# Query chunks outermost in both attentions, with the work behind attention run chunk by chunk inside it

### Which function is being tuned?

```python
# x: (2048, 128) float32; _layernorm has no weights
x = x + 0.5 * L0_ffn(_layernorm(x))   # 8 experts, probabilities over 0.3 are counted
x = x + L0_attn(_layernorm(x))        # 16 heads of 8, q and k normalised, times qk_scale
x = x + 0.5 * L0_ffn(_layernorm(x))
x = x + 0.5 * L1_ffn(_layernorm(x))   # shared expert + 32 routed experts
x = x + L1_attn(_layernorm(x))        # 16 heads of 8, rotary positions
x = x + 0.5 * L1_ffn(_layernorm(x))

# attention, both layers (b = 1, t = 2048)
attn = softmax(q @ k.T)               # per head, over all 2048 keys
out = (attn @ v).reshape(b, t, d) @ Wout + bout

# L1_ffn: 4 groups of 8 are selected, then 4 of the 32 experts; capacity 320 rows
shared = (silu(xf @ sg) * (xf @ su)) @ sd
flat_e = top_idx.reshape(-1)
pos = cumsum(onehot(flat_e), axis=0) - 1   # arrival position of a token at its expert
keep = pos < capacity
h = silu(buf @ wg) * (buf @ wu); out_e = h @ wd
return shared + sum over 4 of gate * out_e[flat_e, pos]
```

### Which lines change?

Attention now has the query chunk outermost and the four groups of heads inside, so a chunk's output is complete after 4 of the 16 iterations (64 key tiles). From the second chunk on, TensorE's key-tile loop calls `beside`, which issues at fixed key tiles the output projection, the transposes, the small feed-forward's products (first attention only), the logits and the counting matmuls of the chunk before, all in one bank of their own (SIDE); the accumulator has one bank instead of two. VectorE does the chunk's residual, norms, softmax of the gates and its routing between the evictions of two iterations, with the inverse square roots computed on VectorE; `route` works on four tiles and is called four times instead of two. The counting matmuls are issued 6 key tiles behind the logits. GpSimd scatters a chunk's rows, 16 indirect DMAs, as soon as the chunk's slots are there. After the last iteration the same steps follow for the last chunk alone. The values are written once in the layout that the products read, for all heads, and the experts' weight ring, the shared expert's weights and some scratch tiles have memory of their own; their first loads are no longer held back by a norm.

```diff
-ACC = 6
+ACC, SIDE = 6, 7
+PERIOD = QUADS * NT
...
                 for j in range(NT * TOPK):
-                    if j == NT * TOPK // 2:
-                        pool.wait_ge(s.slots, 2)
+                    if j % (TPC * TOPK) == 0:
+                        pool.wait_ge(DS.slots, j // (TPC * TOPK) + (1 if i == 3 else NCH + 1))
...
+            def inverse_root(y, v):
+
+                h, w = ROOT[:, 0, :].bitcast(I32), ROOT[:, 1, :]
+                link(nc.vector.tensor_scalar(h, v.bitcast(I32), 1, None, ALU.logical_shift_right))
+                link(nc.vector.tensor_scalar(y.bitcast(I32), h, -1.0, 1597463007.0, ALU.mult, ALU.add))
+                for _ in range(3):
+                    link(nc.vector.tensor_tensor(w, y, y, ALU.mult))
+                    link(nc.vector.scalar_tensor_tensor(out=w, in0=w, scalar=-0.5, in1=v, op0=ALU.mult, op1=ALU.mult))
+                    link(nc.vector.scalar_tensor_tensor(out=y, in0=w, scalar=1.5, in1=y, op0=ALU.add, op1=ALU.mult))
+
+            def chunk_norm(c, dst, done):
+
+                ts_ = slice(TPC * c, TPC * c + TPC)
+                for t in range(TPC * c, TPC * c + TPC):
+                    last = nc.vector.bn_stats(st[:, t, :], X[:, t, :])
+                link(last)
+                for t in range(TPC * c, TPC * c + TPC):
+                    last = nc.vector.bn_aggr(mv[:, t, :], st[:, t, :])
+                link(last)
+                link(nc.vector.tensor_scalar(sm[:, 0, ts_], mv[:, ts_, 1], LN_EPS, None, ALU.add))
+                inverse_root(sm[:, 2, ts_], sm[:, 0, ts_])
+                for t in range(TPC):
+                    tt = TPC * c + t
+                    last = nc.vector.tensor_scalar(dst[:, t, :], X[:, tt, :], mv[:, tt, 0:1], sm[:, 2, tt:tt + 1],
+                                                   ALU.subtract, ALU.mult)
+                last.then_inc(done, 1)
...
                 for it in range(ITERS):
-                    step(it)
-                nc.vector.tensor_copy(km[:, 7:8], AT[:, ITERS - 1, 0:1]).then_inc(s.heads_done, 1)
-                for c in range(NCH):
-                    dve.wait_ge(s.values, NCH + c + 1)
-                    last = nc.vector.tensor_tensor(X[:, TPC * c:TPC * c + TPC, :], X[:, TPC * c:TPC * c + TPC, :],
-                                                   PS[:, c, :].rearrange("p (t d) -> p t d", t=TPC), ALU.add)
-                link(last)
-                nc.vector.tensor_copy(km[:, 6:7], X[:, 0, 0:1]).then_inc(s_x_ready, 1)
+                    evict(it)
+                    c, q = it // QUADS - 1, it % QUADS
+                    if it == QUADS - 1:
+                        route_setup()
+                    if it % QUADS == QUADS - 1:
+                        after_attention(i, it // QUADS)
+                        if rope:
+                            before_routing(i, it // QUADS)
+                    elif c >= 0 and q == 0:
+                        if rope:
+                            turn_and_route(i, c)
+                        else:
+                            second_ffn(i, c)
+                            before_routing(i, c)
+                    elif c >= 0 and q == 1 and not rope:
+                        turn_and_route(i, c)
+                if not rope:
+                    second_ffn(i, NCH - 1)
+                    before_routing(i, NCH - 1)
+                turn_and_route(i, NCH - 1)
+
...
+            def after_attention(i, c):
...
+                dve.wait_ge(DS.out_projected, done + c + 1)
+                link(nc.vector.tensor_tensor(xc, xc, PS[:, SIDE, :].rearrange("p (t d) -> p t d", t=TPC), ALU.add))
+                if i == 1:
+                    chunk_norm(c, XNC, SF.normed)
...
+            def second_ffn(i, c):
...
+                dve.wait_ge(SF.in_psum, c + 1)
+                nc.vector.tensor_copy(XNT[:, c * CH:c * CH + CH], PS[:, SIDE, :]).then_inc(SF.turned, 1)
...
+            def before_routing(i, c):
+
+                ts_ = slice(TPC * c, TPC * c + TPC)
+                chunk_norm(c, XN[:, ts_, :], DS.normed)
...
+            def turn_and_route(i, c):
+
+                done = NCH if i == 4 else 0
+                dve.wait_ge(DS.in_psum, done + c + 1)
+                nc.vector.tensor_copy(XNT[:, c * CH:c * CH + CH], PS[:, SIDE, :]).then_inc(DS.turned, 1)
+                route(i, c)
+
...
+            def route(i, c):
...
+                dve.wait_ge(DS.logits, done + c + 1)
...
+                                            AX.X, ALU.add).then_inc(DS.members, 1)
...
+                dve.wait_ge(DS.counted, done + c + 1)
...
+                nc.vector.tensor_copy(srow[:, tk], slotf[:, tk]).then_inc(DS.slots, 1)
...
+                dve.wait_ge(DS.slots, had + NCH)
...
+                    c, m = n // (2 * PERIOD) - 1, n % (2 * PERIOD) // 2
+                    if not rope and c >= 0 and n % 2 and m == 24:
+                        gate_exps(c)
+                if not rope:
+                    gate_exps(NCH - 1)
+
+            def gate_exps(c):
+
+                act.wait_ge(FS.shifted, c + 2)
+                nc.scalar.activation(FF[:, 1, :], FF[:, 0, :], ACT.Exp).then_inc(FS.exps, 1)
 
...
                 def weigh(m):
 
                     it, kt = m // NT, m % NT
                     if kt == 0:
-                        pe.wait_ge(s.v_ready, it + 1)
+                        pe.wait_ge(s.acc_free, it + 1)
                     for j in range(4):
-                        last = nc.tensor.matmul(PS[32 * j:32 * j + VW, ACC + it % 2, :], VQ[:, it % 2, kt, j, :],
+                        last = nc.tensor.matmul(PS[32 * j:32 * j + VW, ACC, :], VQ[:, kt, 4 * (it % QUADS) + j, :],
                                                 PR[:, (2 * m + j // 2) % PRING, CH * (j % 2):CH * (j % 2) + CH],
...
+                def out_projection(c, t):
+
+                    if t == 0:
+                        pe.wait_ge(s.out_steps, 3 * QUADS * (c + 1))
+                        if c:
+                            pe.wait_ge(d.slots, done + c)
+                    for q in range(QUADS):
...
+                def ffn_turn(c):
+                    pe.wait_ge(SF.normed, c + 1)
+                    for t in range(TPC):
+                        last = nc.tensor.transpose(PS[:, SIDE, P * t:P * t + P], XNC[:, t, :], ident)
...
+                def turn(c):
+                    pe.wait_ge(d.normed, done + c + 1)
...
+                def beside(c, k):
+
+                    if k in (6, 8, 10, 12):
+                        out_projection(c, (k - 6) // 2)
+                    if rope:
+                        if k == 18:
+                            turn(c)
+                        elif k == 24:
+                            logits(c)
+                        elif k == 30:
+                            counts(c)
+                    else:
+                        if k == 17:
+                            ffn_turn(c)
+                        elif k == 22:
+                            ffn_gates(c)
+                        elif k in (25, 28):
+                            ffn_products(c, (k - 25) // 3)
+                        elif k == 34:
+                            turn(c)
+                        elif k == 39:
+                            logits(c)
+                        elif k == 45:
+                            counts(c)
+
                 with pe.If(bound_is_large(pe, s)):
...
-                        if n % (STEPS * NCH) == 0:
-                            pe.wait_ge(LQ[n // (STEPS * NCH)], loaded)
                         scores(n)
                     if m:
                         weigh(m - 1)
+                    if m >= PERIOD:
+                        beside(m // PERIOD - 1, m % PERIOD)
...
-                    if t % TPC == TPC - 1:
-                        last.then_inc(s.values, 1)
+                for k in range(PERIOD):
+                    beside(NCH - 1, k)
```

More of the change, by code:

```diff
@@ L71 @@
 GT = 2
+NORMS = (0, 1, 4)
 FAR = float(2 * ROWS)
@@ L270, in build @@
         FS = sems("f", "gates shifted exps products banks_free")
+        DS = sems("d", "out_projected normed in_psum turned logits members counted slots")
+        SF = sems("sf", "normed in_psum turned")
+        HS = sems("sh", "hidden silu down added")
         AS = {i: sems(f"a{i}", "projected squared banks_free squares head_sums roots spread unit high "
-                    "inverse rest parts values scores exps v_ready out_ready heads_done middle "
-                    "flag flag_row max_scores maxima maxima_in_qt out_steps")
+                    "inverse rest parts values scores exps v_ready out_ready middle "
+                    "flag flag_row max_scores maxima maxima_in_qt out_steps acc_free")
               for i in (1, 4)}
-        MS = {i: sems(f"m{i}", "shared_weights logits squares l2_norms rows_taken members counted summed "
-                    "shifted exps slots shared_hidden shared_silu shared_down shared_added "
+        MS = {i: sems(f"m{i}", "rows_taken summed "
+                    "shifted exps "
```

(170 more changed lines are left out.)

269 lines of the change are left out of this document (113 added, 156 removed).

### What does the profiler show before the change?

The page is one execution under the profiler, slowest core; times in us unless marked ns, Lnnn a source line. Parts: engine busy times, 40 slices in busy tenths (PEclk is TensorE's granted clock), DMA queues, the critical chain, the costliest instruction groups (busy, mean ns, idle before and its releaser), DMA issues.

```text
span 1857.0 us, 23017 instructions
## 1 busy us (share of the span) xinstructions
PE 1382.6 (74%) x8556; PEld 524.6 (28%) x8556; DVE 593.1 (32%) x1564; ACT 1110.0 (60%) x1424; POOL 312.2 (17%) x326
## 2 busy tenths in 40 slices
PE   5649999999999632698815699999999983348881
PEld 4301111111114411566613111111111142236661
DVE  5712121221212770233367021121212237113334
ACT  2449999999996200122203699999999950102220
POOL 0000000000000057355500000000000003735552
PEclk8879999999999656899958799999999995669996
DMA  6480000000000101245333700000000001114543
GB/s 238 128 217 1 1 1 1 1 1 1 1 1 1 43 34 38 80 132 145 96 137 85 192 1 1 1 1 1 1 1 1 1 10 53 45 47 137 137 131 122
DMA packets 100457, 105.15 MB, mean 57 GB/s; under 512 B 13753, under 2 KB 84999, under 8 KB 100112
## 3 DMA queue, kind: packets, MB, share of 16 engines
q1 hardware_dynamic: 89840, 88.51, 16.9%
q0 software_dynamic: 10240, 13.31, 2.1%
q10 hardware_dynamic: 288, 2.10, 0.3%
HBM read 65.74 MB, written 44.11 MB: 59 GB/s over the span
## 4 chain that ended last, share of the span: by engine, by line
ACT 51%; PE 18%; issue 10%; DVE 8%; DMA 5%; another core or an unknown queue 4%; SPq 3%; POOL 0%; POOLq 0%; DVEq 0%; ACTq 0%
ACT RB L1061 50%; PE PS L1365 5%; PE PS L1377 4%; DMA RB<-expert_rows 3%; DVE X L929 2%; PE PS L1300 2%; PE PS L1157 1%; PE PS L1354 1%; DVE X L580 1%; SPq L338 1%; DVE st L536 1%; DMA Qt<-q_parts 1%; PE PS L1326 1%; PE PS L1337 1%
## 5 line engine op out<-in xcount | busy, mean ns | idle before, releaser
L1061 ACT ACTIVATE RB<-PS 128x1024 f32<-128x1024 f32 x1024 | 939.4, 1809 | 52.5 <-PE PS L1238 52.4
L1249 PE MATMUL PS<-RB,XNT 128*9 128x512 f32 x4096 | 538.0, 598 | 1.1 <-ACT RB L1061 1.1
L1238 PE MATMUL PS<-Qt,Kt 50*128 50x512 bf16 x2048 | 401.5, 390 | 115.2 <-issue 41.5
L492 POOL DMA_INDIRECT expert_rows<-RA,gsl x128 | 126.4, 987 | 1327.7 <-DVE gsl L845 1289.3
L1238 PEld LDWEIGHTS PS<-Qt,Kt 50*128 50x128 bf16 x2048 | 97.7, 93 | 703.8 <-ACT RB L1061 660.5
L741 DVE COPY RA<-PS 128x512 f32<-128x512 f32 x32 | 22.1, 691 | 804.1 <-PE PS L1249 804.1
L501 POOL DMA_INDIRECT weighted_terms<-RB,DI x192 | 182.9, 952 | 188.8 <-issue 120.5
L1076 ACT ACTIVATE RB<-PS 128x320 f32<-128x320 f32 x128 | 56.0, 437 | 239.2 <-PE PS L1365 151.2
L1365 PE MATMUL PS<-RB 128*128 128x320 f32 x512 | 163.2, 464 | 0.5 <-DVE RB L908 0.3
L747 DVE RECIPROCAL XNT<-XNT 128x512 f32<-128x512 f32 x32 | 107.1, 3348 | 0.1
L1365 PEld LDWEIGHTS PS<-RB 128*128 128x128 f32 x512 | 95.9, 197 | 38.9 <-issue 5.4
(11 more groups left out here) (203 smaller groups left out, 877.1 us busy)
## 6 DMA issues: line engine op xcount, KB each, us to landing
RB<-expert_rows SPq DMA_DIRECT2D x64, 204.0 KB
RB<-in_L_ffn_wg_dram SPq DMA_DIRECT2D x64, 128.0 KB
RB<-in_L_ffn_wu_dram SPq DMA_DIRECT2D x64, 128.0 KB
RB<-in_L_ffn_wd_dram SPq DMA_DIRECT2D x64, 128.0 KB
RB<-weighted_terms SPq DMA_DIRECT2D x16, 512.0 KB, 7.0
expert_rows<-Z SPq DMA_DIRECT2D x1, 6528.0 KB, 20.0
Qt<-q_parts SPq DMA_DIRECT2D x32, 200.0 KB
Kt<-k_parts SPq DMA_DIRECT2D x32, 192.0 KB
```

The source lines that it names most:

```text
L492: nc.gpsimd.indirect_dma_start(XD, bass.IndirectOffsetOnAxis(srow[:, j:j + 1], 0), XNW[:, j // TOPK, :], None, bounds_check=ROWS - 1, oob_ ...
L1061: nc.scalar.activation(PR[:, n % PRING, :], PS[:, slot:slot + 2, :].rearrange("p a b -> p (a b)"), ACT.Exp).then_inc(s.exps, 1)
L1238: last = nc.tensor.matmul(PS[:, 2 * (n % RSLOT) + side, :], Kt[r0:r0 + Q_ROWS, pair, P * kt:P * kt + P], Qt[r0:r0 + Q_ROWS, it, p, :], sta ...
L1249: last = nc.tensor.matmul(PS[32 * j:32 * j + VW, ACC + it % 2, :], VQ[:, it % 2, kt, j, :], PR[:, (2 * m + j // 2) % PRING, CH * (j % 2):C ...
```

### How long did it take before?

| | before |
| --- | --- |
| time, median of 3 runs | 1855.21 us (1854.85 to 1860.68) |
| time of the profiled execution | 1858.84 us |
| its span in the profile | 1857.0 us |
| TensorE busy | 1382.6 us (74%) |
| ScalarE busy | 1110.0 us (60%) |
| VectorE busy | 593.1 us (32%) |
| GpSimd busy | 312.2 us (17%) |

### What happened to the run time?

The edit saved 4.5% of the run time.

The changed kernel takes 1771.42 us (median of 9 runs, 1766.11 to 1778.57) against 1855.76 us (10 runs) for the kernel before in the same measurements: a ratio of 0.9547, with a 95% interval of 0.9526 to 0.9568. It is faster, by 84 us, where 1694 us and a gain of 161 us had been forecast; 1771 lies above the range.

What follows compares the result with a forecast made beforehand. The prediction took ScalarE's exponentials to bound the attention stages and a chain of dependent steps to fill the stretches behind them. From 1855 us it took 181 saved and added 20 given back: 1694 us, between 1650 and 1765.

Steps and rivals of the forecast that it cites:

- What bounds the attention: In the attention stages ScalarE is the bound: 469 of 470.5 us are exponentials; TensorE shows 433 us, VectorE 84.
- What leaves the path behind the attentions: Between attention and first expert, 80 us in place of 174.7 and about 63 in place of 149: 181 us saved.
- TensorE's and VectorE's pieces ahead of the scores: In both attentions, TensorE's side pieces sometimes precede scores and VectorE's work may delay the accumulator's eviction: 20 us given back.
- The step that failed: Beside the exponentials, little hold-up expected from scatter bursts of 20 us, as the old scatter ran about 50 us before VectorE's wait.
- the rival: Six scatters beside exponentials each hold engines 20 us and 8.5 more: 171 us, about 1885 with doubled stalls; slower: chance 0.03.

### Why was the prediction wrong?

**The main cause of the measured outcome.** The change removed 176 us of serial work behind the two attentions and gave 102 us back inside them, about 77 us of it because GpSimd issued the sixteen indirect DMAs of a chunk (its scatters) back to back, 1.27 us apart, beside the exponentials, and TensorE's signals to ScalarE then came late. The kernel took 1771.4 us where 1694 had been forecast. With nothing changed but a wait that spaces them by two key tiles (3.67 us), the kernel took 1701.4 us (0.9142 of the kernel before, 0.9126 to 0.9159), and the two attentions went from 525.6 and 519.3 us to 486.5 and 482.4.

**What bounds the attention: right.** The exponentials were said to be the bound, with room for more work on TensorE and VectorE. With the side work in them and all scatters put behind them, the attentions took 487 and 483 us against 473 and 469 before, while TensorE's busy time rose from 433 to 454 us in the first and VectorE's from 84 to 165 us.

**What leaves the path behind the attentions: right.** The forecast was 80 us in place of 175 after the first attention and 63 in place of 149 after the second, 181 us saved. Measured between the last exponential and the first expert: 83.6 in place of 176.7 and 67.7 in place of 151.0, which is 176.4 us.

**TensorE's and VectorE's pieces ahead of the scores: right in kind, somewhat low.** They were put at 20 us for both attentions. With the scatters spaced, the attentions are 13.2 us each longer than before, 26 us together; by the starts of the exponentials, in the first attention 2.5 us of a chunk go to the four pieces of the output projection and 3.4 us to an eviction that stands behind VectorE's norm.

**The step that failed** is the sentence that "little" of the scatters' hold-up was to be expected from runs of sixteen scatters, 20 us each: it put the wait for hand-overs beside the exponentials at nothing. The forecast had named the rival: in the old trace VectorE waited 37.2 us for nothing visible while the scatters ran, and the same could strike beside the exponentials. It was set aside because the old run of 64 scatters had gone on for about 50 us when that wait began. That read a wait's beginning as the beginning of the disturbance, and one stretch's delay as a property of the scatters. The same old trace has two earlier waits of ScalarE, in the shared expert, for products of TensorE that, counted in their order, had ended at 698.9 and 701.2 us:

```profile
706.24 0.60 ACT L1071 ACTIVATE RA<-PS 128x512 f32<-128x512 f32 x1 [7.81 <-issue]
717.43 0.60 ACT L1071 ACTIVATE RA<-PS 128x512 f32<-128x512 f32 x1 [10.59 <-remote]
```

The first late signal there is recorded at 697.8 us (by 0.67 us), 32 us after the first scatter at 666.1 and only 10 us after TensorE had begun the shared expert's long run of products at 687.8. The signals that VectorE awaited are recorded at 755.9 and 756.1, for products that had ended at 703.0 and 719.2. In the new kernel ScalarE's first late start came 10 us after the first scatter, and the loss returned in each of the six chunks whose scatters run beside the exponentials, 12.4 to 13.6 us. The price of the rival, 20 us and 8.5 us more per chunk, was too high by a factor of two; its term in the sum, none, was too low by 77 us. With 77 us in it the sum would have been 1694 + 77 = 1771 us. That this meets the measured 1771 so closely is in part luck: 17 us were gained in the start, the experts and the end, which had no term, against 5 us less saved behind the attentions and 6 us more lost to the pieces.

**What the hold-up consists of.** In one chunk ScalarE waited 1.53, 0.39, 4.62 and 3.75 us for TensorE's signal (one came 7.7 us after the profile has the scores done), and then TensorE ran at half clock (granted 0.50) for 7 us more, its eight products at 1.89 us in place of 1.05. It isn't the amount of data: sixteen plain DMAs of the same rows, issued by SyncE at 0.48 us each in the same place, left the attentions at 487.0 and 482.4 us. Nor do the scattered rows themselves pile up: the packets of the first and of the last of the sixteen scatters began 1.7 and 1.5 us after the issue. It isn't a fixed price for a scatter either: at one per 1.83 us, still all sixteen in a row, the attentions lasted 487.4 and 482.5 us, and the whole 1698.6 us in one run; in two runs of eight at 1.27 us they lasted 510.9 and 509.0 us, the whole 1752.6. The lateness builds up over four to eight scatters and outlasts the last one: TensorE's last late signal came about 2.6 us after the start of the last scatter in runs of eight, about 3.5 us in runs of sixteen, and 8.6 us in the old run of 64.

**What stays open:** by which path dense indirect DMAs make TensorE's signals late, and whether the products themselves end late or only their signals, since the profile models the ends of matmuls. (In the old kernel, between 704 and 719 us, TensorE's products also started 2.1 to 3.5 us apart with no visible reason.) In the old kernel the signals were on time until about 30 us into the scatters, beside the exponentials for 5 to 10 us; that it takes dense scatters and a dense run of products together would fit both, and is not tested. No run issued plain DMAs from GpSimd, or varied the number of rows, their size or the increments of the semaphore. About 17 us of the gain lie in the start, the experts and the end, and were not pursued.

### What carries over to other kernels?

Work moved under a bound engine must be priced for what it does to that engine's hand-overs, not only for its own engine's time: a releaser called "remote", on instructions of usual length in a kernel of one core, says that the hand-over is late, and the trace's records of semaphore updates say whose signal it was. When a trace shows such a wait beside some transfer, put the transfer's full price in the range if it is to be moved beside the bound, and look first whether it can be spaced: here one wait on the exponentials' count was worth 76 us. A delay before a disturbance becomes visible in one stretch is no safe length for another.

### What did the runs show of the hardware that was not expected?

Indirect DMAs issued by GpSimd every 1.27 us, which kept the DMA engines only 15% busy, made semaphore updates of TensorE, which neither issues nor awaits a DMA there, 0.3 to at least 5.9 us late, and through them held up ScalarE; the updates of ScalarE and VectorE stayed on time. At 1.83 us apart they held up nothing. SyncE's plain DMAs of the same rows, 0.48 us apart, held up nothing either.

The Trainium skill, page "SBUF — State Buffer", section "Who interferes with whom", holds that only VectorE and GpSimd share ports and says that "PE and ACT never wait on anyone". As far as the time of ScalarE's instructions goes the trace agrees: the exponentials that ran beside the scatters took their usual 1.02 us. Their starts do not: ScalarE stood still beside dense scatters for 4.62 and 3.75 us in one chunk, waiting for TensorE's signal, and a rule on ports does not tell that.

The Trainium skill, page "DMA: Bandwidth & Descriptors", section "SWDGE vs HWDGE vs iDMA", says that DMAs issued by SyncE or ScalarE never take the path through the descriptor rings that GpSimd writes. The run with SyncE's plain DMAs fits with a cause on that path, and does not show it.
